# First-weight low parts by TensorE and ScalarE, and a new order at both ends of the expert stage

## The edit

`w1_difference` computes `W1 - high(W1)` on PE, as an identity product of the raw weights plus a product of the high part with a negated identity, into banks 6 and 7; ACT copies it out as the low part. Five of the eight differences stand in the rounds of the second search in the place of filler products, three behind the prefix. The eight subtractions on DVE go. ACT makes the high parts before it copies the prefix totals. Expert 1's rows are turned in the middle of `first(0)`, and ACT copies them after two of the four Gelus of expert 0. The last expert's `second` writes bank 1, no longer waits for the copy of expert 6's result, and has expert 6's output transposes in its middle.

```diff
+        def y_bank(e):
+            return 6 if e < E - 1 else 1
+        def w1_bank(e):
+            return (6, 7)[e % 2]
+        W1_IN_ROUND = {u: u - ROUNDS for u in range(ROUNDS, 2 * ROUNDS)}
...
+            nc.scalar.activation(neg_r[:, :], ident[:, :], ACT.Copy, scale=-1.0).then_inc(neg_made, 1)
...
-            act.wait_ge(above_ready, 1)
-            nc.scalar.activation(totals[:, 0, :], banks[:, 2, 0:P], ACT.Copy).then_inc(above_copied, 1)
             act.wait_ge(ld_w1, 16)
             for e in range(E):
                 nc.scalar.activation(w1_r[:, HI, e, :], w1_raw[:, e, :], ACT.Copy).then_inc(w1_high, 1)
+            def w1_rest(e):
+                act.wait_ge(w1_diff, e + 1)
+                nc.scalar.activation(w1_r[:, LO, e, :], banks[:, w1_bank(e), :], ACT.Copy).then_inc(w1_low, 1)
+            for e in range(ROUNDS):
+                w1_rest(e)
+            act.wait_ge(above_ready, 1)
+            nc.scalar.activation(totals[:, 0, :], banks[:, 2, 0:P], ACT.Copy).then_inc(above_copied, 1)
+            for e in range(ROUNDS, E):
+                w1_rest(e)
...
-                nc.scalar.activation(yT[:, e // 2 % 2, slots_of(e)], banks[:, 6, 0:CAP], ACT.Identity,
+                nc.scalar.activation(yT[:, e // 2 % 2, slots_of(e)], banks[:, y_bank(e), 0:CAP], ACT.Identity,
...
-                if e + 1 < E:
+                    if e == 0 and f == FT // 2 - 1:
+                        x_part(1)
+                if 1 <= e < E - 1:
                     x_part(e + 1)
...
+            def w1_difference(e):
+                pe.wait_ge(neg_made, 1)
+                pe.wait_ge(w1_high, e + 1)
+                if e >= 2:
+                    pe.wait_ge(w1_low, e - 1)
+                mm(banks[:, w1_bank(e), :], ident[:, :], w1_raw[:, e, :], start=True, stop=False)
+                mm(banks[:, w1_bank(e), :], neg_r[:, :], w1_r[:, HI, e, :], start=False, stop=True).then_inc(w1_diff, 1)
...
             for u in range(2 * ROUNDS):
-                if u > 0:
+                if u in W1_IN_ROUND:
+                    w1_difference(W1_IN_ROUND[u])
+                elif u > 0:
                     keep_busy(10, P)
...
             last.then_inc(prefix_ready, 1)
+            for e in range(ROUNDS, E):
+                w1_difference(e)
...
-            def second(e):
+            def second(e, between=None):
                 pe.wait_ge(ld_w2, 16)
-                if e >= 1:
+                if 1 <= e < E - 1:
                     pe.wait_ge(yT_copied, e)
                 for f in range(FT):
+                    if between and f == FT // 2:
+                        between()
                     pe.wait_ge(gelu_done, FT * e + f + 1)
-                    last = mm(banks[:, 6, 0:CAP], w2_sb[:, e, f, :], gT[:, e % 2, f, :],
+                    last = mm(banks[:, y_bank(e), 0:CAP], w2_sb[:, e, f, :], gT[:, e % 2, f, :],
                               start=f == 0, stop=f == FT - 1)
...
             expert_in(0)
-            for e in range(E):
+            first(0, lambda: expert_in(1))
+            for e in range(1, E):
                 first(e)
                 if e >= 2:
                     expert_out(e - 2)
                 if e + 1 < E:
                     expert_in(e + 1)
-                if e >= 1:
-                    second(e - 1)
-            second(E - 1)
-            expert_out(E - 2)
+                second(e - 1)
+            second(E - 1, lambda: expert_out(E - 2))
             expert_out(E - 1)
...
-            for e in range(E):
-                dve.wait_ge(w1_high, e + 1)
-                v.tensor_tensor(w1_r[:, LO, e, :], w1_raw[:, e, :], w1_r[:, HI, e, :].bitcast(f32),
-                                op=ALU.subtract).then_inc(w1_low, 1)
```

More of the change, by code:

```diff
@@ L191, in adaln_attention_moe_kernel @@
         b2_sb = sb("b2_sb", [P, E])
+        neg_r = sb("neg_r", [P, P], f32r)
         slotting = ExitStack()
@@ L222, in adaln_attention_moe_kernel @@
         w1_high, w1_low, x_high = sem("w1_high"), sem("w1_low"), sem("x_high")
+        neg_made, w1_diff = sem("neg_made"), sem("w1_diff")
         yT_copied, rows_ready = sem("yT_copied"), sem("rows_ready")
@@ L1046, in expert_in, with first @@
                 last.then_inc(x_ready, 1)
-            def first(e):
+            def first(e, between=None):
                 pe.wait_ge(x_copied, e + 1)
```

## The program it belongs to

```python
logits = x @ Wr + br
top_vals, top_idx = jax.lax.top_k(logits, TOPK)
w = jax.nn.softmax(top_vals, axis=-1)
key_mat = jnp.where(flat_idx[None, :] == jnp.arange(E)[:, None], w_flat[None, :], NEG)
kv, ki = jax.lax.top_k(key_mat, cap)              # cap = 320
tok = flat_tok[ki]
xe = x[tok]
h1 = jnp.einsum('ech,ehf->ecf', xe, W1) + b1[:, None, :]
h1 = jax.nn.gelu(h1, approximate=False)
y = jnp.einsum('ecf,efh->ech', h1, W2) + b2[:, None, :]
out = jnp.zeros_like(x).at[tok.reshape(-1)].add((y * gate[..., None]).reshape(-1, H))
out = out.reshape(B, S, H) + hidden_states
return _layer_norm(out, gamma, beta)
```

## Where the time went without the edit

| | before |
|---|---|
| time, median of 3 | 438.27 us (437.82 to 438.34) |
| profiled execution | 436.78 us |
| its span | 435.0 us |
| PE / DVE / ACT / POOL busy in the span | 361.8 / 336.9 / 280.9 / 199.6 us |
| search, first count to last | about 326.7 to 345.8 us |
| first gather issued, last scatter issued | 357.65 us, 411.03 us |

### Profiler output for the unedited kernel

One profiled execution on the slowest core, in us unless ns is written; L12 is line 12 of the kernel. 1 busy time (PEld: TensorE's weight loads), 2 busy tenths in 40 slices (PEclk: granted clock), 3 DMA queues, 4 the chain that ended last, 5 costly groups with the idle time before them and its releaser, 6 DMA issues.

```text
span 435.0 us, 8053 instructions
## 1 busy us (share of the span) xinstructions
PE 361.8 (83%) x2552; PEld 316.5 (73%) x2552; DVE 336.9 (77%) x1301; ACT 280.9 (65%) x850; POOL 199.6 (46%) x216
## 2 busy tenths in 40 slices
PE   2478999999999999999999999999856758999200
PEld 0366889998999899899899999988755634887100
DVE  3868798899989989989989989986777684343167
ACT  1338878887898898798888888887420042564103
POOL 4037687754445435444364364265230017777500
PEclk9969999999999999999999999999979859999755
DMA  9996000000000000000000000000089303360053
GB/s 189 272 348 123 0 2 2 1 2 2 1 2 1 2 2 1 2 1 2 0 2 2 0 2 2 0 2 1 3 195 326 62 2 43 49 32 31 0 193 97
DMA packets 35226, 21.74 MB, mean 50 GB/s; under 512 B 16584, under 2 KB 32344, under 8 KB 35056
## 3 DMA queue, kind: packets, MB, share of 16 engines
q1 hardware_dynamic: 31888, 18.32, 15.9%
q0 software_dynamic: 1280, 1.67, 3.7%
q10 hardware_dynamic: 2016, 1.25, 1.0%
HBM read 16.64 MB, written 5.57 MB: 51 GB/s over the span
## 4 chain that ended last, share of the span: by engine, by line
PE 63%; DVE 15%; ACT 6%; DMA 6%; issue 4%; POOL 3%; SPq 2%; POOLq 0%; ACTq 0%; DVEq 0%
PE banks L823 15%; PE banks L825 14%; PE banks L824 14%; PE banks L864 8%; PE banks L1064 4%; DMA mod<-mod_dram 2%; ACT S L644 2%; DVE kT L1236 2%; PE banks L998 2%; DVE S L1231 2%; DMA y_got<-ye_dram 1%; SPq L422 1%; POOL S L540 1%; ACT pT L657 1%; DMA xe_sb<-h_dram,token_of 1%
## 5 line engine op out<-in xcount | busy, mean ns | idle before, releaser
L540 POOL TENSOR_TENSOR S<-S,rowinv 128x512 f32<-128x512 f32 x64 | 94.0, 1469 | 123.3 <-DVE rowinv L1258 123.2
L644 ACT ACTIVATE S<-S,rowmin 128x128 f32<-128x128 f32 (+1 forms) x256 | 113.6, 447 | 34.2 <-DVE rowmin L1231 34.2
L1231 DVE CUSTOM_DVE_ANT_0 S<-banks,bias_sb 128x128 f32<-128x128 f32 (+1 forms) x256 | 76.0, 353 | 14.3 <-PE banks L825 14.2
L1236 DVE TENSOR_TENSOR pT<-banks,pT 128x512 fp32r<-128x512 f32 x96 | 65.7, 684 | 5.8 <-ACT pT L657 5.3
L864 PE MATMUL banks<-ident,S 128*128 128x128 f32 x384 | 57.7, 273 | 3.6 <-DVE pT L1236 2.7
L657 ACT ACTIVATE pT<-banks 128x512 fp32r<-128x512 f32 x96 | 56.2, 585 | 1.4 <-PE banks L864 1.4
L644 ACT ACTIVATION_READ_ACCUMULATOR S<-S,rowmin 128x1 f32 x256 | 48.9, 191 | 0.0
L687 ACT ACTIVATE kT<-banks 128x512 fp32r<-128x512 f32 x64 | 37.2, 597 | 16.5 <-PE banks L825 13.9
L864 PEld LDWEIGHTS banks<-ident,S 128*128 128x128 f32 x384 | 44.0, 139 | 5.1 <-DVE pT L1236 3.7
L1236 DVE TENSOR_TENSOR kT<-banks,kT 128x512 fp32r<-128x512 f32 x64 | 42.5, 685 | 4.8 <-ACT kT L687 3.6
L1236 DVE TENSOR_TENSOR u_r<-banks,u_r 128x512 fp32r<-128x512 f32 x64 | 43.4, 679 | 3.1 <-ACT u_r L669 3.1
(11 more groups left out here) (275 smaller groups left out, 859.5 us busy)
## 6 DMA issues: line engine op xcount, KB each, us to landing
mod<-mod_dram SPq DMA_DIRECT2D x1, 2304.0 KB, 10.6
bias_sb<-band_dram SPq DMA_DIRECT2D x1, 2048.0 KB, 10.3
y_got<-in_L_ffn_W_dram SPq DMA_DIRECT2D x1, 2048.0 KB, 13.7
ye_dram<-zeros SPq DMA_DIRECT2D x1, 1024.0 KB, 13.2
h_dram<-hn SPq DMA_DIRECT2D x1, 1024.0 KB, 7.1
ye_dram<-hn SPq DMA_DIRECT2D x1, 1024.0 KB, 9.0
y_got<-ye_dram ACTq DMA_DIRECT2D x2, 512.0 KB, 6.0
xr<-in_L_attn_x_dram SPq DMA_DIRECT2D x1, 896.0 KB, 8.5
```

Source lines behind the costliest of these rows:

```text
L540: t_(part, part, rowinv[:, r, HG * k:HG * k + HG].unsqueeze(2) .to_broadcast([P, HG, hi - lo]), op=ALU.mult).then_inc(normed, 1)
L644: nc.scalar.activation(part, part, ACT.Exp, scale=-1.0, bias=rowmin[:, r, k:k + 1], accum_out=rowsum[:, r, k:k + 1]).then_inc(expd, 1)
L1231: v.tensor_tensor_reduce(out=dst, in0=src, in1=row, scale=-1.0, scalar=3e38, op0=ALU.add, op1=ALU.min, accum_out=rowmin[:, r, col:col + 1] ...
L1236: return v.tensor_tensor(dst, src, high.bitcast(f32), op=ALU.subtract)
```

## On the chip

The edit saved 0.73% of the run time.

| | before | after |
|---|---|---|
| time, median of 8 runs | 438.14 us (437.78 to 439.36) | 434.85 us (434.23 to 437.07) |
| ratio | 1 | 0.9927 (95% interval 0.9909 to 0.9945) |
| profiled execution, its span | 436.78, 435.0 us | 435.12, 433.4 us |
| last scatter issued | 411.03 us | 409.44 us |

The change saves 3.2 us (0.0073 of 438.14; 2.4 to 4.0 by the interval).

A forecast was written before the change was run, and what follows sets the result against it. From the search on, a chain sets the end: DVE/PE counting rounds, slot arithmetic, POOL's twenty gathers and twenty scatters, final loads. Terms 0.2 - 1.4 - 1.3 = -2.5 us on 438.3 gave 435.7 us, 8 in 10 between 434.2 and 437.7.

The forecast's parts named there:

- +0.2: Search and prefix: differences replacing PE fillers fit the slot, three behind the prefix may be slower; 0 to +1.5 us, likeliest +0.2.
- -1.4: First three gathers: removing the DVE subtractions beside them gives 1.4 us, and every later POOL instruction moves with it.
- -1.3 us: End: POOL's 1.58 us idle before the sixteenth scatter becomes 0.30, through rows turned inside the last and first products; 1.3 us.
- The step that failed: After the gathers: every later POOL instruction moves with their 1.4 us, since POOL issues nearly back to back.
- the POOL term: First gathers: 1.4 us saved and carried through later POOL instructions; the rest of PE's gain hidden behind POOL's issue rate.
- The strongest way to a slower end: Rounds and after the prefix: PE runs differences at half clock, giving 442.1 us; chance of slower 0.07.

## Looking back

### Why the prediction came out as it did

The prediction was 435.7 us, in a range of 434.2 to 437.7; 434.85 us was measured. The total was right and the way there only partly: one step failed, and of the terms +0.2, -1.4 and -1.3 us (together 435.8 us) the first two were off by 0.7 and 0.8 us in opposite directions. That the total came out within 1 us is in part luck.

**The main cause.** Of the 3.2 us about half, 1.57 us, is the new end: the last expert's second product in its own bank, with expert 6's transposes in its middle. From PE's transposes into expert 7 to the last scatter the old end took 16.46 us in three traces, the new one 14.88 or 14.89 us in five. With that edit alone the kernel took 0.9966 (0.9941 to 0.9992) of the time before. The mechanism: POOL used to idle 1.58 and 1.88 us (the two traces of the kernel before) for expert 6's rows and then had five scatters to issue, 1.29 us each. Now those rows are there in time, and the eight scatters from expert 5 on follow each other with only POOL's usual 0.30 us between them. The prediction had this as 1.3 us; the size was off by 0.3 us.

**The differences on PE and ACT: +0.2 us predicted, about -0.45 us measured.** The prediction said that a difference of raw and high weights takes 1.2 to 1.3 us and fits in the 1.36 us of a round's fillers; it took 1.35 us, and its rounds took 1.91 us. That was read from a round at full clock: two others of the kernel before had a mean granted clock of 0.51 and 0.69 and took 2.13 and 2.12 us. With differences in the place of fillers all rounds of the second search had 1.00, and from its first to its last count passed 0.4 us less. Over both searches 0.19 us of that is left (22.68 us on average in the four kernels with the differences, 22.87 in the other four traces); the start of the first search, where PE's code is the same in all kernels, took longer in three of the four, and whether the change has a part in that wasn't tried. The prediction also feared that the three differences behind the prefix would run at half clock and hold the next products back. The reverse happened: with the differences in place PE's granted clock behind the prefix was 1.00 where it had been 0.50, and the prefix stage itself took 1.81 us in the four kernels with them, against 2.03 to 2.10 in the others.

**The gathers: -1.4 us predicted, about -0.6 us measured.** That the subtractions slow POOL was right: without them POOL issues the first three gathers in 3.8 us, with them in 5.0 us, and with eight useless subtractions put back the first gather went from 1.22 to 1.63 us again. The two behind it took 1.00 and 1.07 us even so, and the three 4.3 us, so only part of the slowing was brought back. The price was too high in two ways. The prediction took 0.98 us for each free gather, but the first took 1.22 us, so the issue gained 1.2 and not 1.4 us. And less of it reached PE: from the token numbers to the landing of the first rows the kernels with the subtractions took 8.87 us on average (8.78 to 9.01), the three without 8.30 us (8.24 to 8.43). The rows' landing follows the start of the third gather, which came 0.69 us sooner; the other 0.5 us was that gather's own time on POOL. The Trainium skill, "SBUF — State Buffer", section "Who interferes with whom", states that a DVE instruction with two SBUF inputs contends with a GpSimd instruction that reads SBUF. These subtractions have two SBUF inputs, and a gather takes its row numbers from SBUF; the traces agree with that rule where the subtractions run back to back, 5.0 against 3.8 us. Of the three gathers beside the useless ones only the first was slower by more than 0.1 us, and which access was held up no run here shows.

**The step that failed** is that every later POOL instruction moves with the gathers "since POOL issues nearly back to back", and that the rest of PE's gain is hidden behind POOL. In seven of the eight traces POOL waited for rows that PE had still to deliver, and that last wait, not POOL's issue before it, set the end; only the scatters behind it go by POOL's pace. With the low parts alone changed POOL was 1.2 us early at the gathers and then idled 2.19 us before expert 5's rows (1.67 us in the kernel before); in the changed kernel it idles 1.72 us at the same place. With eight useless subtractions put back into the changed kernel, POOL reached its fourth gather 0.48 us later after the token numbers, idled 0.90 us instead of 1.72 before expert 5's rows, and issued the last scatter no later (53.14 against 53.31 us after the token numbers). The exception is the new order without the new low parts: there the longest wait is 0.36 us, and the two engines finish together. What counted is how early PE's work comes, and so the second expert's rows, turned inside the first product, have a share that the prediction put at nothing beside the POOL term: from the transposes into expert 0 to those into expert 2 the kernels with that edit took 7.16 to 7.68 us (mean of four 7.41), those without 6.98 to 9.34 us (mean of four 8.28), about 0.9 us. That share wasn't isolated in a run of its own: the new order at both ends gained 2.5 us and the new end alone 1.5 us, which leaves 1.0 us, with overlapping intervals. And the clock moves the stretch by more than this share from trace to trace.

The sum of the means, -1.57 (end) - 0.19 (search) - 0.26 (prefix) - 0.57 (landing) - 0.87 (second rows) = -3.46 us, is close to the measured -3.2, closer than the scatter of the last term lets one expect.

**Why the step looked right.** The one trace that it was read from was an exception. PE's granted clock was 1.00 all through the first expert there; in the second trace of the same kernel, and in the six traces of the others, it fell to 0.50 after PE had waited for the first rows and their copies. What made the exception stays open. In it POOL idles only once, before expert 6's scatters; in the second trace it also idles 1.67 us before expert 5's. The Trainium skill, "TensorE: Matmul & The Clock Gate", section "What's actually happening", says that this clock knows just two levels, 1.2 and 2.4 GHz; the traces agree, with single-pass products of 320 columns 0.27 us apart at a granted 0.50 and 0.15 us apart at 1.00.

**The strongest way to a slower end**, differences at half clock in every round, did not occur: in the changed kernel the rounds of the second search ran at 1.00, and it was the kernel before that had two of them at 0.51 and 0.69.

### What to carry to other kernels

When two engines feed each other through a long stage, look for the waits of the one that ends last: POOL's waits for rows pointed to PE's order of work, and of 1.2 us by which POOL's own instructions were shortened 0.5 us went into its next wait (1.67 to 2.19 us). Give the last item of a pipeline its own buffer and hand over the last but one in the middle of it, since the work behind the last hand-over is served one by one. Before pricing a chain from one trace, compare its time with the timed median; a trace 1.4 us under it lacked the wait before expert 5's rows.

### What the runs showed of the hardware that was not expected

- The same code before the search ended between 323.13 and 325.66 us in eight traces, a spread near the size of the whole effect; only stretches counted from a common instruction could be compared.
- The clock fell in the first expert even with PE kept busy until 0.92 us before the rows landed (0.41 us in another kernel), and seven more filler products bought nothing (0.9938 against 0.9927).
- Gathers issued faster did not land faster by as much: the first rows landed 2.59 to 2.83 us after the end of the third gather on POOL when it took 1.49 or 1.50 us there, and 3.24 to 3.44 us when it took 0.99 or 1.00. Counted from its start, it was 4.09 to 4.32 and 4.24 to 4.43 us: a gather that takes longer on POOL does not land later by as much.
- With products of 512 columns in the place of PE's fillers the granted clock stayed at 1.00 in rounds where it had been 0.51 and 0.69, and each of those rounds was 0.2 us shorter.
